# A transformer layer with biased attention: the value matmuls of two key tiles in one batch, behind every second tile's transposes

**Profiler page.** How to read it: one execution, slowest core, us unless ns; L and a number is a source line. 1 busy time by engine, 2 the same in 40 slices (tenths; PEclk the granted TensorE clock), 3 DMA queues, 4 the chain that set the end, 5 groups by cost and what they waited for, 6 DMA issues and landing times.

```text
span 787.8 us, 17167 instructions
## 1 busy us (share of the span) xinstructions
PE 724.3 (92%) x5608; PEld 507.3 (64%) x5640; DVE 566.5 (72%) x1013; ACT 585.7 (74%) x804; POOL 555.8 (71%) x284
## 2 busy tenths in 40 slices
PE   2858589999999999999999999999999998599997
PEld 1434456666666666666666666666666666579987
DVE  6884577787887777777777787878777877852241
ACT  2635288888888888888888888888888885693360
POOL 5080068988887889988879789878888857555270
PEclk9979799999999999999999999999999999899999
DMA  9966589888888888888998888888888860000101
GB/s 284 374 234 205 204 259 325 270 265 269 269 268 290 269 265 267 266 273 260 263 296 273 263 269 266 276 266 282 274 268 264 269 200 18 0 1 1 54 0 53
DMA packets 61722, 176.73 MB, mean 224 GB/s; under 512 B 7808, under 2 KB 18560, under 8 KB 61696
## 3 DMA queue, kind: packets, MB, share of 16 engines
q1 hardware_dynamic: 59584, 169.05, 67.3%
q10 hardware_dynamic: 1152, 4.19, 1.4%
q0 software_dynamic: 960, 3.15, 1.1%
HBM read 161.69 MB, written 14.68 MB: 224 GB/s over the span
## 4 chain that ended last, share of the span: by engine, by line
PE 80%; DVE 6%; DMA 5%; SPq 3%; ACT 3%; issue 2%; POOL 0%; DVEq 0%; ACTq 0%
PE banks L711 28%; PE banks L700 20%; PE banks L723 19%; PE banks L1108 6%; PE banks L1093 5%; DMA k_parts<-big 3%; SPq L284 2%; DMA q_parts<-big 2%; PE banks L697 1%; PE banks L529 1%; PE banks L1048 1%; DVE big L450 1%; DVE big L451 1%; DVE big L392 1%; DVE big L367 1%
## 5 line engine op out<-in xcount | busy, mean ns | idle before, releaser
L589 POOL TENSOR_TENSOR ring<-ring,neg_mask 128x1024 f32<-128x1024 f32 x224 | 475.1, 2155 | 149.5 <-DMA ring<-in_bias 125.3
L609 DVE CUSTOM_DVE_ANT_0 ring<-banks,ring 128x1024 f32<-128x1024 f32 x256 | 313.3, 1224 | 117.3 <-issue 98.8
L650 ACT ACTIVATE ring<-ring,neg_max 128x1024 f32<-128x1024 f32 x256 | 295.2, 1153 | 68.9 <-DVE neg_max L609 68.9
L711 PE MATMUL banks<-ident,ring 128*128 128x128 f32 x2048 | 267.5, 274 | 2.6 <-DVE big L625 1.6
L711 PEld LDWEIGHTS banks<-ident,ring 128*128 128x128 f32 x2048 | 239.5, 141 | 40.6 <-issue 3.1
L700 PE MATMUL banks<-k_st,q_st 128*128 128x512 f32 x512 | 191.4, 455 | 12.1 <-ACT big L338 7.4
L671 ACT ACTIVATE big<-banks 128x512 f32<-128x512 f32 x320 | 183.8, 595 | 19.0 <-PE banks L711 16.1
L723 PE MATMUL banks<-big,v_st 128*32 128x256 f32 x2048 | 162.5, 391 | 0.0
L700 PEld LDWEIGHTS banks<-k_st,q_st 128*128 128x128 f32 x512 | 79.5, 189 | 106.5 <-DVE neg_max L609 81.9
L625 DVE COPY big<-banks 128x512 f32<-128x512 f32 x192 | 131.7, 686 | 2.4 <-PE banks L711 2.4
L723 PEld LDWEIGHTS banks<-big,v_st 128*32 128x32 f32 x2048 | 41.9, 108 | 44.1 <-issue 42.6
(11 more groups left out here) (117 smaller groups left out, 541.6 us busy)
## 6 DMA issues: line engine op xcount, KB each, us to landing
ring<-in_bias SPq DMA_DIRECT2D x248, 512.0 KB, 4.5
q_st<-q_parts SPq DMA_DIRECT2D x64, 128.0 KB, 3.9
k_st<-k_parts SPq DMA_DIRECT2D x64, 128.0 KB, 4.3
k_parts<-big SPq DMA_DIRECT2D x24, 256.0 KB
ring<-in_bias ACTq DMA_DIRECT2D x8, 512.0 KB, 15.9
q_parts<-big SPq DMA_DIRECT2D x16, 256.0 KB
ctx_all<-in_x SPq DMA_DIRECT2D x2, 1024.0 KB, 9.9
big<-in_mask SPq DMA_DIRECT2D x2, 1024.0 KB, 22.0
```

What stands on the lines that cost most here:

```text
L589: pool.tensor_tensor(ring[:, t, :], ring[:, t, :], neg_mask[:, bass.ds(u // H, 1), t, :].rearrange("p o k -> p (o k)"), ALU.add).then_inc( ...
L609: nc.vector.tensor_tensor_reduce(out=ring[:, t, :], in0=banks[:, s:s + 2, :].rearrange("p b n -> p (b n)"), in1=ring[:, t, :], scale=-1.0, ...
L650: act.activation(ring[:, t, :], ring[:, t, :], ACT.Exp, scale=-1.0, bias=neg_max[:, parity, t:t + 1]).then_inc(probs_ready, 1)
L711: last = nc.tensor.transpose(banks[:, 4 + half, k * P:(k + 1) * P], ring[:, t, kt * P:(kt + 1) * P], ident[:, :])
```

**Starting point.**

- median of three runs: 788.41 us (787.58 to 788.54)
- the profiled execution's own time: 789.59 us
- its span in the profile: 787.8 us
- TensorE matmuls busy: 724.3 us (92%)
- VectorE / ScalarE / GpSimd busy: 566.5 / 585.7 / 555.8 us (72 / 74 / 71%)
- granted TensorE clock, mean: 0.977 of full speed

**Task.**

```python
x = _ln(src) * (1.0 + scale) + shift            # scale, shift: from the time step
q, k, v = (x @ W + b, split into 16 heads of 16)
scores = einsum('bhqd,bhkd->bhqk', q / sqrt(16), k) + attention_bias
scores = where(src_mask, -inf, scores)
probs  = softmax(scores, axis=-1)
ctx    = einsum('bhqk,bhkd->bhqd', probs, v)    # back to (B, S, 256)
x  = x + (ctx @ Wo + bo)
ff = gelu2((_ln(x) * g2 + beta2) @ W1 + b1) @ W2 + b2
return x + ff
```

**Change tried.** In `head` of TensorE, `values` is not called in each round any more. In the rounds with odd t it is called twice, for key tiles t-1 and t. The first of the two, which waits for the copies, the values and the saved sums of the previous head, thereby comes behind the transposes of tile 1. No other engine's program changes.

```diff
                     transposes(u, t)
                     if t == 1 and before >= 2:
                         back(pe, u - 2)
-                    if before >= 1:
+                    if before >= 1 and t % 2:
+                        values(u - 1, 1 - parity, t - 1)
                         values(u - 1, 1 - parity, t)
```

**Predicted.** TensorE was taken as the path, at 2.10 us a round. Three pairs losing 0.11 us and one gaining 0.12 made 0.21 us a head, 6.5 us over 31 heads: 795 us, 8 chances in 10 for 779 to 808.

**Outcome.** Slower: a run takes 0.6% more time than it did.

| | before | after |
|---|---|---|
| median | 788.47 us (six runs) | 793.57 us (six runs, 791.94 to 796.03) |
| ratio | | 1.006, 95% interval 1.004 to 1.0081 |
| span of the profiled execution (its own time) | 787.8 us (789.59) | 794.2 us (796.03) |
| matmuls busy | 724.3 us | 710.4 us |
| mean granted TensorE clock | 0.977 | 0.975 |

The kernel became 0.6% slower: 5.1 us of medians. The two profiled executions differ by 6.4 us, but the one after entered the heads 3.4 us later: the weight load of its first mask matmul (line 697, one group a head) comes at 104.78 us, against 101.40 before. The change touches nothing ahead of that. From the first to the last of these loads it is 542.43 us before and 546.57 us after, 4.1 us more. In the steady part a head takes 17.45 us before; after, 17.54 and 17.63 in turn, 17.585 in the mean. Over the 31 heads with values that is 4.2 us.

A forecast was written before the change was run, and what follows sets the result against it.

The forecast's parts named there:

- The bound: Middle stage: TensorE is the path, its scores, transposes and values taking 0.56, 0.97 and 0.57 us, 2.10 a round.
- The place of the stall: Second half of the transposes after tiles 0, 4, 6: due at 2.52 us, waits for VectorE's bank 5 copy until 2.75.
- The exception: Tile 2's bank 5 is copied by ScalarE, which should be in time, so its two rounds gain 0.12 us.
- The length of a stalled pair: Two rounds whose even tile (0, 4, 6) VectorE copies: 4.31 us with a 0.23 us wait, 0.11 more than before.
- The length of a free pair: Two rounds on TensorE without any wait: 4.08 us instead of 4.20.
- the saving of a pair: One switch between matmul kinds goes away in two rounds on TensorE, estimated at 0.12 us.
- The sum: Per head, 3 x 0.11 - 0.12 = 0.21 us more; over 31 heads 6.5 us.
- The way to the other side: VectorE's copy arrives in time, all four pairs gain 0.12 us: 15 us, 773.5 us; faster by over 0.2% had 0.23.

**Why the prediction was right in sign and size, and which terms were off.**

The main cause of the 0.6%: putting the values of two key tiles together saves TensorE at least 1.04 us a head, and three new waits take back about 1.17 us. In each of them the transposes of an odd tile stop until VectorE has copied those of the even tile before it out of PSUM bank 5.

| kernel | waits for the copy, a head | head, us | ratio to before |
|---|---|---|---|
| before | 0 | 17.45 | 1 |
| changed | 3 | 17.585 | 1.006 |
| changed, ScalarE copies the tiles 2 and 6 instead of 2 and 5 | 2 | 17.175 | 0.9902 |
| changed, ScalarE copies 3 and 5 | 4 | 17.98 | 1.0194 |
| changed, even copies of VectorE cut to a quarter (three of four blocks left out) | 0, but for 0.1 us in every second head | 16.41 | 0.9612 |

Each wait costs 0.39 to 0.41 us a head, whichever way it is added or removed. The saving is read from the last row: 17.45 - 16.41 = 1.04 us. The loss is 17.585 - 16.41 = 1.175 us, over three waits 0.39 each. Two controls put the moved copy and the shortened copies into the kernel before: 1.0001 and 0.9992 of its time.

- The bound: TensorE was taken to be the path, with rounds of 2.10 us. The controls bear it out: less work on VectorE or a copy moved to ScalarE changed nothing while values stood between two tiles' transposes.
- The place of the stall: the second half of the odd tile's transposes, behind the copy of an even tile that VectorE does after its `shift` (bias and row maximum). The copy's end and the restart were put at 2.70 and 2.75 us after the scores' start. The trace after has 2.71 (412.65 - 409.94) and 2.76 (412.70 - 409.94).
- The exception: the pair of rounds 2 and 3, whose even tile ScalarE copies, was expected without a stall. It has none.
- The length of a stalled pair was put at 4.31 us and measured 4.35. It is fixed by the late copy: what TensorE saves ahead of the copy only lengthens the wait.
- The length of a free pair was put at 4.08 us and measured 3.93. The step that failed is the saving of a pair, put at 0.12 us: it is about 0.26 (1.04 / 4). The 0.12 was taken off two values groups in a row, as 0.57 + 0.45 us, and that holds: they take 0.99 to 1.00 us. What was put at nothing is the change at the first transposes. They were left at the 0.97 us that they take where values follow, but now scores follow, which start 0.79 to 0.80 us after them (401.87 to 402.66, 410.51 to 411.31). For the same reason the second half of the odd tile's transposes is wanted earlier than 2.52 us, so that the stall is 0.39 to 0.41 us and not 0.23.
- The sum: 3 x 0.11 - 0.12 = 0.21 us a head was forecast, 6.5 us in all. Measured in the heads: 0.135 us, 4.2 us in all. The forecast of 795 us stands beside 793.57. The saving and the stall were both put too low. Within a stalled pair these two misses cancel for a reason, as the end of the copy fixes its length; that the free pair, 0.15 us shorter than forecast, is nearly made up by three stalled pairs, each 0.04 us longer, is luck.
- The way to the other side, the copy in time in all pairs, was priced at 773.5 us, a gain of 15 us. With the short copies, which come close to that case, the kernel took 760.13 us beside 790.72 before: 30.6 us less, twice the gain that was forecast. That kernel leaves out most of the copied data, so it shows the size of the gain and not a way to it.

The Trainium skill, "Perfetto Trace Analysis", section "Optimizing Tensor Performance", says that independent matmul groups should rotate through different PSUM banks, so that VectorE and ScalarE empty one while the next group runs. This case agrees: banks 4 and 5 exist once, the values group in bank 6 was what ran while they were emptied, and without it TensorE stops 0.4 us at each copy that comes late. The same page of the Trainium skill, section "Optimization Strategy", reads a gap that recurs on the engine that should be saturated as a sign that buffers may be short. Here it recurs 83 times in 490 us, and it goes when the copy is short or on another engine; a second pair of banks was not tried.

**What to carry to other kernels.**

A matmul group between two uses of the same buffer is also the time in which another engine empties it; before batching such groups, count from the start of the round when the copy ends and when the next writer wants the bank. Here part of the gain could be had by moving a late copy: with ScalarE on the tiles 2 and 6 instead of 2 and 5 the changed order took 0.990 of the time before. A chain of waits that moves to another engine is not a proof: GpSimd stood there with 18%, and the heads still shortened from 17.585 to 16.41 us with its work unchanged.

**What was not expected of the hardware.**

The order of matmul kinds costs more than the busy times tell. From the start of eight transposes to the next group it is 0.97 us when column-tiled values (32 columns) follow, and 0.79 us when full-width scores follow. The weight loads stand idle 0.17 us ahead of each values group and 0.41 us ahead of the scores behind one, but not ahead of scores that follow transposes; there 0.28 us of idle time stands ahead of the next transposes.

Heads now alternate between 17.54 and 17.63 us, where all took 17.45 before. In every second head the first shift starts 0.97 us after its scores' start, in the others 0.87, and the copy behind it is late by as much: the stop ahead of tile 1's second four transposes is 0.28 us in such a head and 0.18 in the others. The late shift is there in the kernel before, too (0.95 us, 425.74 to 426.69, against 0.86, 408.29 to 409.15, one head earlier), but as long as values followed each tile, the head did not show it. Why it starts later was not tested.
